# Indirect transfers of a mixture-of-experts stage: fills between them replaced by waits for the one two places ahead

## Chip, cores and metric

The kernel runs on one core of a Trainium2 chip. The metric is the device time of one execution in microseconds (us), taken over several runs. The engines are TensorE (PE), VectorE (DVE), ScalarE (ACT), GpSimd (POOL) and SyncE (SP), which here only issues transfers between memory and on-chip memory.

## What is computed

A vision tower of two layers over 128 images, each cut into 13 x 13 = 169 tokens of 128 channels. All is float32.

```python
h = tok(x)                      # shifted images, layer norm, 8x8 patch convolution: [128, 169, 128]
h = h + attn_L0(layernorm(h))   # 256 neurons, softmax of scale / (distance + 0.1)
h = h + ffn_L0(layernorm(h))    # one matmul on values rounded to fp8
h = h + attn_L1(layernorm(h))   # softmax(x x^T / sqrt(512)) x, within each image
h = h + moe_L1(layernorm(h))
```

The last step is the one that matters here. Each of the N = 21632 tokens picks the 6 best of 64 experts. Every (token, pick) pair gets a place in its expert's list, up to a capacity of 4056 rows:

```python
router_probs = softmax(x @ router_w.T + bias)
topk_p, topk_i = top_k(router_probs, 6)
expert_in[expert, slot] = x_flat[token]             # scatter by expert and slot
hg, hu = expert_in @ w_gate, expert_in @ w_up
expert_out = (silu(hg) * hu) @ w_down
sparse = segment_sum(gate * expert_out, token)      # back to the tokens
return shared_out + sparse
```

## The kernel before

Two blocks run one after the other. `front` does the convolution and the first attention, four image positions at a time, up to about 800 us. `back` does the rest, in three parts.

**Scattering.** A hand-written braid on every engine runs 64 steps over pairs of images (first-layer FFN and attention, parts of kind 'b') beside 43 groups of four 128-token tiles for the router (kind 'r'; the last group has one tile). For each tile DVE writes a row per token into `xr` (the normalised token, the 64 gates, ranks and token number: 226 words, 904 bytes) and six row numbers per token into `idxs`. POOL's `scatter` then issues one indirect transfer per tile and pick, 24 per group and 1014 in all, each of 128 rows from `xr` into the expert lists `xed` in device memory (line 991). `xr` and `idxs` have four slots; before DVE fills a slot again (`scattered`, called from `norm`, whose next instruction is line 1478), it waits on the slot's semaphore `scat[slot]` for the 24 transfers of four groups before. After the last group DVE builds tables of which list each 128-row tile belongs to (`tables_late`, up to line 1687).

**Experts.** SP waits for the tables and for all scattered rows (`scattered_up_to`, line 1081), then loads 270 groups of four 128-row tiles of the lists, one transfer per tile (`load_rows`, line 1061, into the same buffer `xr`), four groups ahead of their reuse. PE transposes them, multiplies by the experts' weights, DVE and ACT do the silu, PE multiplies by the down weights (line 1242), and ACT copies the result times the gate into `yo` (`copy_y`, line 1378). DVE's `pick` computes the destination rows `idxy` (line 1702). Both `yo` and `idxy` have ES = 4 slots and wait on `yo_out[slot]` for the transfers of four groups before. POOL's `spread` issues four indirect transfers per group, 1080 in all, each of 128 rows of 512 bytes from `yo` into `ytk` (line 1003), which holds six partial results per token.

**Sums.** Each of 43 groups loads its six partial results (`load_y`, line 1066, 1536 KB in one transfer) and the shared part, and DVE adds them (`add_up`, from line 1735). Thirty of these groups are woven into the last expert groups, one for every two expert groups; thirteen follow behind the last expert group, after SP's `spread_up_to` (line 1085).

The order on each engine is the program's. POOL has nothing else to do in `back`: first all groups of `scatter`, then all of `spread`, each as a loop over four groups per round with the ends written out. In both, each indirect transfer is followed by a fill of a tile `pace` of 128 x 256 words, which waits for the fill before it (semaphore `paced`); the transfers themselves wait for nothing but their group's data.

Of the kernel before, what the change touches and what calls it, by code (L numbers as in the profile page):

```python
# [21 lines left out]
T = NI * NI  # L22
# [789 lines left out]
def back(nc, io, sb0, sem, bank, wide, c, h1d, h3d, h4d, xed, ytk, out):  # L812
# [28 lines left out]
    zrow = sb("zrow", [128, XW])  # L841
    pace = sb("pace", [128, 256])

# [83 lines left out]
    for name in ("s_wt", "s_c", "s_c2", "s_z", "s_half",  # L927
# [5 lines left out]
                 "th_r", "sa_r", "hs_r", "hst_done", "hsT_r", "sh_done", "h4_r",  # L933
                 "first_v", "first_p", "early_v", "early_p", "late_v", "late_p", "tab_ready", "tail_z", "paced",
                 "xet_done", "xeT_r", "geu_done", "the_r", "ae_r", "hh_r", "ht_done", "hT_r", "dn_done", "gd_r", "idxy_r", "yo_r",
# [5 lines left out]
    h4_out = [sem(f"h4_out{i}") for i in range(2)]  # L941
    scat = [sem(f"scat{i}") for i in range(4)]
    xin_in = [sem(f"xin_in{i}") for i in range(ES)]
    yo_out = [sem(f"yo_out{i}") for i in range(ES)]
    yg_in = [sem(f"yg_in{i}") for i in range(2)]
# [21 lines left out]
    with nc.Block() as block:  # L967
        @block.gpsimd
        def _(p):
# [11 lines left out]
            def scatter(g, slot, rnd):  # L981

                nj = tiles_of(g)
                p.wait_ge(n["row_r"], g + 1)
                p.wait_ge(n["rank_r"], g + 1)
                p.wait_ge(n["base_r"], g + 1)
                p.wait_ge(n["idx_r"], g + 1)
                p.nop(nofuse=True)
                for j in range(nj):
                    for k in range(TOPK):  # L990
                        p.indirect_dma_start(  # L991
                            xed[:, :], bass.IndirectOffsetOnAxis(ap=idxs[:, slot, j, k:k + 1], axis=0),
                            xr[:, slot, j, :], None, bounds_check=ZR - 1, oob_is_err=False).then_inc(scat[slot], 16)
                        after(p, n["paced"], TOPK * TG * g + TOPK * j + k)
                        p.nop(nofuse=True)
                        p.memset(pace[:, :], 0.0).then_inc(n["paced"], 1)  # L996

            def spread(q, slot, rnd):
                p.wait_ge(n["idxy_r"], q + 1)
                p.wait_ge(n["yo_r"], q + 1)  # L1000
                p.nop(nofuse=True)
                for j in range(TG):
                    p.indirect_dma_start(  # L1003
                        ytk[:, :], bass.IndirectOffsetOnAxis(ap=idxy[:, slot, j:j + 1], axis=0),
                        yo[:, slot, j, :], None, bounds_check=128 * NY - 1, oob_is_err=False).then_inc(yo_out[slot], 16)
                    after(p, n["paced"], TOPK * T + TG * q + j)
                    p.nop(nofuse=True)
                    p.memset(pace[:, :], 0.0).then_inc(n["paced"], 1)  # L1008

# [4 lines left out]
        def _(sp):  # L1014
# [64 lines left out]
            def scattered_up_to(groups):  # L1079
                for k in range(4):  # L1080
                    sp.wait_ge(scat[k], 16 * TOPK * sum(tiles_of(g) for g in range(k, groups, 4)))

            def spread_up_to(stop):
                for k in range(ES):
                    sp.wait_ge(yo_out[k], 16 * TG * len(range(k, stop, ES)))

# [210 lines left out]
        def _(a):  # L1297
# [74 lines left out]
            def copy_y(q, slot, rnd):  # L1372
                a.wait_ge(n["dn_done"], q + 1)
                a.wait_ge(n["gd_r"], q + 1)
                if not isinstance(q, int) or q >= ES:
                    a.wait_ge(yo_out[slot], 16 * TG * rnd)
                for j in range(TG):
# [10 lines left out]
        def _(v):  # L1388
# [93 lines left out]
            def scattered(g, slot, rnd):  # L1482

                if not isinstance(g, int) or g >= 4:
                    v.wait_ge(scat[slot], 16 * TOPK * TG * rnd)

# [203 lines left out]
            def pick(q, slot, rnd):  # L1690
# [8 lines left out]
                if not isinstance(q, int) or q >= ES:  # L1699
                    v.wait_ge(yo_out[slot], 16 * TG * rnd)  # L1700
                for j, e in enumerate(experts):
# [106 lines left out]
```

## Time and profile before

| | us |
|---|---|
| median of 3 runs | 4348.85 (4342.15 to 4350.06) |
| the profiled execution | 4342.84 |
| its span, first to last instruction | 4341.0 |
| POOL busy | 3167.8 (73%) |
| PE busy | 2955.3 (68%) |
| DVE busy | 2670.1 (62%) |
| ACT busy | 1516.2 (35%) |

The second part of the page cuts the span into 40 slices of 108.5 us, each digit the busy share in tenths:

```profile
PE   3989888447777777777676215777777777766770
DVE  4588888557888888887886303333333333356654
ACT  2567666423333323232322002333333333333330
POOL 1455555203888888888888876888888888888881
PEclk7799999655555555555555557777777677777775
DMA  4555555221333333332222115443444443378857
```

POOL stands at 8 from the tenth slice, where the first scattering transfer starts, to the last but one. DVE is the busiest of the others until slice 22, then PE. The clock of TensorE is granted at half speed (1.2 GHz) through the scattering and between half and full later. The DMA engines are busiest in the first slices and where the sums are loaded. The chain of work that ended last holds only the last addition, so it says nothing about what comes before.

### The profile page before, as it was taken

To read this page: it belongs to the slowest core of one execution; us is meant where nothing else is said; L and a number is where in the kernel's file an instruction comes from. 1 tells how busy PE (TensorE), PEld (TensorE's weight loads), DVE (VectorE), ACT (ScalarE), POOL (GpSimd) and SP (SyncE) were. 2 spreads that over 40 slices of the span, in tenths; PEclk is the share of its full clock that TensorE was granted. 3 is DMA by queue.
4 is the path that set the end of the run, shared out by engine and by line. 5 is a ranking of instruction groups with operands and counts; after the bars stand their busy time and mean duration, and the time that the engine had idled before them with its cause. 6 is when DMAs were issued, how large, how long until landed. Compare 5 with 4: busy or idle time off the path is not lost. (4 is left out here: it accounts for less than half of the span.)

```text
span 4341.0 us, 75982 instructions
## 1 busy us (share of the span) xinstructions
PE 2955.3 (68%) x14869; PEld 2315.8 (53%) x14870; DVE 2670.1 (62%) x10164; ACT 1516.2 (35%) x3699; POOL 3167.8 (73%) x4427
## 2 busy tenths in 40 slices
PE   3989888447777777777676215777777777766770
PEld 2767677324444445544444204666666666666660
DVE  4588888557888888887886303333333333356654
ACT  2567666423333323232322002333333333333330
POOL 1455555203888888888888876888888888888881
PEclk7799999655555555555555557777777677777775
DMA  4555555221333333332222115443444443378857
GB/s 169 171 195 183 200 179 199 80 54 60 105 111 106 106 104 105 101 96 89 94 85 81 66 64 167 121 126 121 122 125 121 122 124 115 118 244 277 248 169 242
DMA packets 427083, 582.16 MB, mean 134 GB/s; under 512 B 64859, under 2 KB 345595, under 8 KB 415445
## 3 DMA queue, kind: packets, MB, share of 16 engines
q1 hardware_dynamic: 343668, 418.11, 31.1%
q0 software_dynamic: 83232, 162.29, 11.0%
q14 instruction: 150, 1.22, 0.1%
q8 instruction: 33, 0.54, 0.0%
HBM read 299.55 MB, written 306.56 MB: 140 GB/s over the span
## 5 line engine op out<-in xcount | busy, mean ns | idle before, releaser
L991 POOL DMA_INDIRECT xed<-xr,idxs x1014 | 1010.7, 997 | 377.6 <-issue 203.0
L1003 POOL DMA_INDIRECT ytk<-yo,idxy x1080 | 1071.2, 992 | 240.8 <-POOL pace L1008 177.2
L1242 PE MATMUL wide<-wdt,hT 64*128 x2160 | 422.2, 353 | 441.1 <-DVE hT L1720 438.8
L1702 DVE TENSOR_TENSOR idxy<-xr 128x1 int32<-128x1 f32 x1080 | 148.0, 160 | 815.6 <-DMA ytk<-yo,idxy 812.8
L1242 PEld LDWEIGHTS wide<-wdt,hT 64*128 64x128 f32 x2160 | 358.7, 249 | 500.8 <-issue 500.3
L1378 ACT ACTIVATE yo<-wide,gd 128x128 f32<-128x128 f32 x1080 | 308.7, 369 | 763.3 <-PE wide L1242 763.3
L1224 PE MATMUL bank<-wgu,xeT 128*128 x2160 | 405.4, 350 | 0.0
L1224 PEld LDWEIGHTS bank<-wgu,xeT 128*128 128x128 f32 x2160 | 386.2, 268 | 1.2
L537 POOL TENSOR_TENSOR lnr<-rr,scb 128x1024 f32<-128x1024 f32 (+1 forms) x43 | 125.1, 2910 | 352.6 <-ACT rr L631 352.6
L1008 POOL MEMSET pace<- 128x256 f32 x1080 | 358.9, 332 | 0.3
L996 POOL MEMSET pace<- 128x256 f32 x1014 | 349.3, 344 | 0.3
L526 POOL TENSOR_TENSOR weff<-w,gam 128x640 f32<-128x640 f32 x169 | 260.9, 1573 | 85.7 <-POOLq L294 76.9
L1214 PE MATMUL bank<-ident,xr 128*128 128x128 f32 x1080 | 235.0, 359 | 120.3 <-DMA xr<-xed 120.3
L1151 PE MATMUL wide<-xn,e 128*128 128x128 f32 (+3 forms) x1024 | 316.4, 439 | 0.0
L554 PE MATMUL bank<-weff,xs 128*128 128x128 f32 x1690 | 258.4, 306 | 14.3 <-DMA gbx<-gbd 14.3
L1214 PEld LDWEIGHTS bank<-ident,xr 128*128 128x128 f32 x1080 | 188.2, 192 | 127.5 <-issue 120.6
L1363 ACT ACTIVATE xeT<-bank 128x512 f32<-128x512 f32 x270 | 163.1, 604 | 246.7 <-PE bank L1214 245.9
L554 PEld LDWEIGHTS bank<-weff,xs 128*128 128x128 f32 x1690 | 230.6, 214 | 32.4 <-DMA gbx<-gbd 15.2
L1151 PEld LDWEIGHTS wide<-xn,e 128*128 128x128 f32 (+3 forms) x1024 | 178.1, 229 | 121.0 <-issue 118.1
L1233 PE MATMUL wide<-ident,hh 128*64 128x128 f32 x1080 | 230.9, 354 | 0.0
L1140 PE MATMUL bank<-xnT 128*128 128x169 f32 (+1 forms) x512 | 198.2, 514 | 37.5 <-ACT xnT L1307 37.5
L1130 PE MATMUL bank<-ident,xn 128*128 128x128 f32 (+1 forms) x256 | 86.3, 389 | 152.8 <-DVE xn L1451 152.8
(312 smaller groups left out, 5963.8 us busy)
## 6 DMA issues: line engine op xcount, KB each, us to landing
xr<-xed SPq DMA_DIRECT2D x1080, 113.0 KB
ytk<-zeros SPq DMA_DIRECT2D x42, 1536.0 KB, 9.6
yg<-ytk SPq DMA_DIRECT2D x42, 1536.0 KB
xs<-in_xcol SPq DMA_DIRECT2D x42, 1280.0 KB
ytk<-yo,idxy POOLq DMA_INDIRECT x1080
xed<-xr,idxs POOLq DMA_INDIRECT x1014
H<-in_ximg SPq DMA_DIRECT2D x4, 2704.0 KB, 18.0
h1d<-H SPq DMA_DIRECT2D x42, 256.0 KB, 2.0
```

Of the source, the lines that this page charges most:

```text
L526: ins = p.tensor_tensor(weff[:, slot, j, :, :], w5[:, :, :], gam[:, bass.ds(TG * g + j, 1), :].rearrange("p o c -> p (o c)").unsqueeze(2). ...
L554: pe.matmul(dst, xs[:, slot, j, k, :], weff[:, slot, j, k, :], start=(k == 0), stop=False)
L991: p.indirect_dma_start(xed[:, :], bass.IndirectOffsetOnAxis(ap=idxs[:, slot, j, k:k + 1], axis=0), xr[:, slot, j, :], None, bounds_check=Z ...
L996: p.memset(pace[:, :], 0.0).then_inc(n["paced"], 1)
L1003: p.indirect_dma_start(ytk[:, :], bass.IndirectOffsetOnAxis(ap=idxy[:, slot, j:j + 1], axis=0), yo[:, slot, j, :], None, bounds_check=128 ...
L1008: p.memset(pace[:, :], 0.0).then_inc(n["paced"], 1)
L1151: last = pe.matmul(pP[0:m, 256 * i + D * h:256 * i + D * h + D], e[0:m2, i, 128 * h:128 * h + m], xn[0:m2, slot, 2 * i + h2_, :], start=(h ...
L1214: last = pe.transpose(eT_[slot % 2][:, j * 128:(j + 1) * 128], xin[:, slot, j, 0:D], ident[:, :])
L1224: last = pe.matmul(eG[slot % 2][:, j * 128:(j + 1) * 128], xeT[:, slot % 2, j, :], wgu[:, bass.ds(e, 1), :].rearrange("p o f -> p (o f)"), ...
L1233: last = pe.transpose(eH[slot % 2][0:F, j * 128:(j + 1) * 128], hh[:, slot % 2, j, :], ident[:, :])
L1242: last = pe.matmul(eO[slot % 2][:, j * D:(j + 1) * D], hT[:, slot % 2, j, :], wdt[:, bass.ds(e, 1), :].rearrange("p o f -> p (o f)"), star ...
L1378: last = a.activation(yo[:, slot, j, :], eO[slot % 2][:, j * D:(j + 1) * D], ACT.Copy, scale=gd[:, slot, j:j + 1])
```

## The change

The fills of `pace` and their semaphore go. Each slot's semaphore becomes two, one for transfers of even and one for transfers of odd place, and each indirect transfer first waits until the one two places ahead of it has landed, across the border of groups too. So at most two indirect transfers are in flight. Whoever waited for a slot's semaphore waits for both halves.

```diff
-    scat = [sem(f"scat{i}") for i in range(4)]
+    scat = [[sem(f"scat{i}_{m}") for m in range(2)] for i in range(4)]
+    HALFG = TOPK * TG // 2
-    yo_out = [sem(f"yo_out{i}") for i in range(ES)]
+    yo_out = [[sem(f"yo_out{i}_{m}") for m in range(2)] for i in range(ES)]
...
                 for j in range(nj):
                     for k in range(TOPK):
+                        at = (TOPK * j + k) // 2
+                        if at > 0:
+                            p.wait_ge(scat[slot][k % 2], 16 * (HALFG * rnd + at))
+                            p.nop(nofuse=True)
+                        elif not isinstance(g, int) or g > 0:
+                            p.wait_ge(scat[(slot - 1) % 4][k % 2], 16 * HALFG * (rnd + (1 if slot else 0)))
+                            p.nop(nofuse=True)
                         p.indirect_dma_start(
                             xed[:, :], bass.IndirectOffsetOnAxis(ap=idxs[:, slot, j, k:k + 1], axis=0),
-                            xr[:, slot, j, :], None, bounds_check=ZR - 1, oob_is_err=False).then_inc(scat[slot], 16)
-                        after(p, n["paced"], TOPK * TG * g + TOPK * j + k)
-                        p.nop(nofuse=True)
-                        p.memset(pace[:, :], 0.0).then_inc(n["paced"], 1)
+                            xr[:, slot, j, :], None, bounds_check=ZR - 1, oob_is_err=False).then_inc(scat[slot][k % 2], 16)
...
                 for j in range(TG):
+                    if j >= 2:
+                        p.wait_ge(yo_out[slot][j % 2], 16 * (TG // 2 * rnd + 1))
+                        p.nop(nofuse=True)
+                    elif not isinstance(q, int) or q > 0:
+                        p.wait_ge(yo_out[(slot - 1) % ES][j % 2], 16 * (TG // 2 * (rnd + (1 if slot else 0))))
+                        p.nop(nofuse=True)
                     p.indirect_dma_start(
                         ytk[:, :], bass.IndirectOffsetOnAxis(ap=idxy[:, slot, j:j + 1], axis=0),
-                        yo[:, slot, j, :], None, bounds_check=128 * NY - 1, oob_is_err=False).then_inc(yo_out[slot], 16)
-                    after(p, n["paced"], TOPK * T + TG * q + j)
-                    p.nop(nofuse=True)
-                    p.memset(pace[:, :], 0.0).then_inc(n["paced"], 1)
+                        yo[:, slot, j, :], None, bounds_check=128 * NY - 1, oob_is_err=False).then_inc(yo_out[slot][j % 2], 16)
...
             def scattered_up_to(groups):
                 for k in range(4):
-                    sp.wait_ge(scat[k], 16 * TOPK * sum(tiles_of(g) for g in range(k, groups, 4)))
+                    for m in range(2):
+                        sp.wait_ge(scat[k][m], 16 * TOPK // 2 * sum(tiles_of(g) for g in range(k, groups, 4)))
```

`spread_up_to`, `copy_y` on ACT, and `scattered` and `pick` on DVE change in the same way: two waits for half the count.

## Rows read from the trace of the kernel before

**Rows 1.** Page: line, engine, op, tiles, count, busy us, mean ns, idle before.

```profile
L991 POOL DMA_INDIRECT xed<-xr,idxs x1014 | 1010.7, 997 | 377.6 <-issue 203.0
L1003 POOL DMA_INDIRECT ytk<-yo,idxy x1080 | 1071.2, 992 | 240.8 <-POOL pace L1008 177.2
L1008 POOL MEMSET pace<- 128x256 f32 x1080 | 358.9, 332 | 0.3
```

**Rows 2.** Timeline, 3000 to 3003 us: start, us, engine, line, idle before.

```profile
3000.54 0.97 POOL L1003 DMA_INDIRECT ytk<-yo,idxy  x1 [0.17 <-POOL pace L1008]
...
3002.01 0.97 POOL L1003 DMA_INDIRECT ytk<-yo,idxy  x1 [0.17 <-POOL pace L1008]
...
3002.92 0.55 DVE L1702 TENSOR_TENSOR idxy<-xr 128x1 int32<-128x1 f32 x4 [3.52 <-DMA ytk<-yo,idxy]
```

**Rows 3.** Waits of POOL, 1042 to 2593 us: total us, times, longest.

```profile
POOL xed L991 <- issue: 203.0, 9, 182.9
```

**Rows 4.** Waits of DVE over the whole span, the same columns.

```profile
DVE idxy L1702 <- DMA ytk<-yo,idxy: 812.8, 245, 7.9
...
DVE xr L1478 <- DMA xed<-xr,idxs: 58.8, 4, 18.4
```

**Rows 5.** Stretches, L991 or L1003 alone: us, POOL busy (count), clock, DMA, GB/s.

```profile
1042.30:2590.50 1548.20, 1010.03 (x1014) 0.52 0.29 94
...
2665.10:3810.70 1145.60, 752.35 (x776) 0.74 0.41 122
3810.70:4188.40 377.70, 255.28 (x241) 0.72 0.84 259
...
3000.53:4256.00 1255.47, 831.45 (x833) 0.73 0.52 158
```

**Rows 6.** Timeline around the end of the scattering and the first spread groups.

```profile
2439.25 0.97 POOL L991 DMA_INDIRECT xed<-xr,idxs  x1 [0.17 <-POOL pace L996]
...
2441.44 1.47 DVE L1478 TENSOR_SCALAR xr<-h3s,mvd,rc 128x128 f32<-128x128 f32 x4 [15.85 <-DMA xed<-xr,idxs]
...
2510.86 0.21 DVE L1687 CAST ttail<-wide 1x64 int32<-1x64 f32 x1
...
2593.18 20.08 SPq L1061 DMA_DIRECT2D xr<-xed  x32
...
2665.16 0.97 POOL L1003 DMA_INDIRECT ytk<-yo,idxy  x1 [25.65 <-issue]
```

**Rows 7.** Stretches, POOL alone: us, busy (count), clock, DMA share, GB/s.

```profile
3004.50:3005.50 1.00, 0.83 (x2) 1.00 0.73 219
...
2634.00:2638.00 4.00, 3.67 (x6) 0.50 0.75 221
```

**Rows 8.** Timeline beside dense loads: fourth transfer of a group, and its waiter.

```profile
2632.37 0.97 POOL L1003 DMA_INDIRECT ytk<-yo,idxy  x1 [0.16 <-POOL pace L1008]
...
2635.89 0.55 DVE L1702 TENSOR_TENSOR idxy<-xr 128x1 int32<-128x1 f32 x4 [4.33 <-DMA ytk<-yo,idxy]
```

**Rows 9.** Timeline with sums: two groups' fourth transfers, and their waiters.

```profile
3918.57 0.97 POOL L1003 DMA_INDIRECT ytk<-yo,idxy  x1 [0.17 <-POOL pace L1008]
...
3924.42 0.97 POOL L1003 DMA_INDIRECT ytk<-yo,idxy  x1 [0.17 <-POOL pace L1008]
3924.84 0.66 DVE L1702 TENSOR_TENSOR idxy<-xr 128x1 int32<-128x1 f32 x4 [3.46 <-DMA ytk<-yo,idxy]
...
3927.96 0.55 DVE L1702 TENSOR_TENSOR idxy<-xr 128x1 int32<-128x1 f32 x4
```

**Rows 10.** Timeline where POOL had waited for ACT's copies into `yo`.

```profile
3822.06 1.14 ACT L1378 ACTIVATE yo<-wide,gd 128x128 f32<-128x128 f32 x4 [6.41 <-PE wide L1242]
...
3824.03 0.97 POOL L1003 DMA_INDIRECT ytk<-yo,idxy  x1 [0.42 <-POOL pace L1008]
...
3835.19 1.14 ACT L1378 ACTIVATE yo<-wide,gd 128x128 f32<-128x128 f32 x4 [5.91 <-PE wide L1242]
...
3837.23 0.97 POOL L1003 DMA_INDIRECT ytk<-yo,idxy  x1 [0.88 <-POOL pace L1008]
```

More of the change, by code:

```diff
@@ L841, in back @@
     zrow = sb("zrow", [128, XW])
-    pace = sb("pace", [128, 256])
     h3s = sb("h3s", [128, 4, TG, D])
@@ L933, in back @@
                  "th_r", "sa_r", "hs_r", "hst_done", "hsT_r", "sh_done", "h4_r",
-                 "first_v", "first_p", "early_v", "early_p", "late_v", "late_p", "tab_ready", "tail_z", "paced",
+                 "first_v", "first_p", "early_v", "early_p", "late_v", "late_p", "tab_ready", "tail_z",
                  "xet_done", "xeT_r", "geu_done", "the_r", "ae_r", "hh_r", "ht_done", "hT_r", "dn_done", "gd_r", "idxy_r", "yo_r",
@@ L1080, in scattered_up_to @@
                 for k in range(4):
-                    sp.wait_ge(scat[k], 16 * TOPK * sum(tiles_of(g) for g in range(k, groups, 4)))
+                    for m in range(2):
+                        sp.wait_ge(scat[k][m], 16 * TOPK // 2 * sum(tiles_of(g) for g in range(k, groups, 4)))
             def spread_up_to(stop):
                 for k in range(ES):
-                    sp.wait_ge(yo_out[k], 16 * TG * len(range(k, stop, ES)))
+                    for m in range(2):
+                        sp.wait_ge(yo_out[k][m], 16 * TG // 2 * len(range(k, stop, ES)))
             sp.wait_ge(n["tab_ready"], 2)
@@ L1375, in copy_y @@
                 if not isinstance(q, int) or q >= ES:
-                    a.wait_ge(yo_out[slot], 16 * TG * rnd)
+                    for m in range(2):
+                        a.wait_ge(yo_out[slot][m], 16 * TG // 2 * rnd)
                 for j in range(TG):
@@ L1484, in scattered @@
                 if not isinstance(g, int) or g >= 4:
-                    v.wait_ge(scat[slot], 16 * TOPK * TG * rnd)
+                    for m in range(2):
+                        v.wait_ge(scat[slot][m], 16 * HALFG * rnd)
             def choose(g, slot, rnd):
@@ L1699, in pick @@
                 if not isinstance(q, int) or q >= ES:
-                    v.wait_ge(yo_out[slot], 16 * TG * rnd)
+                    for m in range(2):
+                        v.wait_ge(yo_out[slot][m], 16 * TG // 2 * rnd)
                 for j, e in enumerate(experts):
```

## The prediction

> **What bounds the kernel now.** The page's groups of instructions come first. GpSimd (POOL) holds the two indirect transfers: 1014 that scatter routed rows into `xed` (line 991) and 1080 that spread expert outputs into `ytk` (line 1003). Each keeps POOL 0.99 to 1.00 us and is followed by a fill of `pace` [rows 1]. The timeline of POOL then shows the beat: transfer at 3000.54, next one at 3002.01, so 1.46 us, of which 0.97 is the transfer, 0.33 the fill and 0.17 a gap ahead of the next transfer [rows 1, 2].
>
> Is that beat the kernel's beat? The waits say yes from 1042 us on. In the scattering stretch POOL's idle time that is not the gap behind a fill is 203.0 us in 9 pieces, and 182.9 of it lies ahead of the first transfer: some 20 us in 1548 us [rows 3]. In the second half VectorE (DVE) waits 812.8 us, in 245 pieces, before `idxy` for transfers to land [rows 4]. So both stretches last as long as POOL's list: 1014 transfers in 1548.2 us (1.528 each), then, once the first loads are in, 776 in 1145.6 us (1.478) and about 240 in 377.7 us (1.574) while the sums are woven in [rows 5]. The front, up to 1042 us, and the last sums behind the last transfer are untouched.
>
> **The two durations the change brings in.** *Flight*: from a transfer's start to the moment its landing is seen. The page gives no figure, but waiters do. The transfer at 3000.54 is the 248th of 1080 (833 remain from it on [rows 5]), so it ends a group of four; DVE, which waits for that group, starts at 3002.92 [rows 2]: 2.38 us. In the scattering stretch 2439.25 to 2441.44 gives 2.19 [rows 6]. Beside dense loads 2632.37 to 2635.89 gives 3.52 [rows 8]. In the stretch with sums 3918.57 to 3924.84 gives 6.27, and the next group, 3924.42, had landed by 3927.96, at most 3.54 [rows 9].
>
> *Restart*: from the releasing event to the start of an indirect transfer that POOL was held back from. Twice ScalarE's (ACT) `yo` copy came last: it ended at 3822.06 + 1.14 = 3823.20 and POOL started at 3824.03, then 3836.33 and 3837.23 [rows 10]. That is 0.83 and 0.90 us. The code there is the form that the change adds (wait, nop, transfer). The lower bound is the 0.17 us between a fill's end and the next transfer [rows 2], which today is issued while the fill still runs. I take 0.83: it is the same instruction behind the same kind of wait, while the 0.17 case has its issue hidden by the fill. This is the choice on which all hangs.
>
> **The change part by part.** *Removed*: 2094 fills of 0.33 to 0.34 us and gaps of 0.17, and the wait of each fill for the one before. Alone it would be worth up to 0.5 us per transfer. *Added*: a wait for the landing of the transfer two places ahead. Transfers of even and of odd place form two chains; in each, one start follows the other by flight + restart, so POOL's beat becomes (flight + restart)/2 where that exceeds the 0.97 that an issue takes. Queued behind the waiting instruction are only further transfers; who waits for those are DVE (`xr` line 1478, `idxy` line 1702), ACT's `yo` copies and SyncE's `scattered_up_to` and `spread_up_to`. Splitting the semaphores in two gives DVE, ACT and SP one more wait on something already due; I cost it at nothing, under the idle time DVE has there [rows 4], and at 0.05 us a group (some 15 us) if that cover goes. Without fills DVE may run a little faster; nothing of that shows while POOL sets the end.
>
> *Scatter*, 1014 transfers. Quiet: (2.19 + 0.83)/2 = 1.51. Before 2400 us other loads run beside it, so I take a flight of 2.35: 1.59. Against 1.528 that is +0.062 x 1014 = +63 us. Ends: 1.51 gives -18; a flight of 2.6, a third of the way to 3.52, gives 1.715 and +190.
>
> *Spread without sums*, 776 transfers. Quiet: (2.38 + 0.83)/2 = 1.605. But 2.38 is seen only at the end of a group, when the four loads of `xr` are over: within each 5.85 us there is a burst with the DMA engines 0.73 busy, as busy as in the stretch (0.75) where the flight was 3.52 [rows 7]. I let a quarter of the transfers have that flight: 2.665 + 0.83 = 3.495, beat 1.75, so (1.75 - 1.478) x 776 = +211. Ends: none of them, 1.605, +99; half, 2.95 + 0.83 = 3.78, 1.89, +320.
>
> *Spread with sums*, 30 rounds of 8 transfers, 377.7/30 = 12.6 us each. Here some four transfers are in flight at once now (6.27 over 1.574); with two I take the long flight as 5.2 and the short ones as 2.55, between 2.38 and the bound of 3.54: a pair at 5.2 + 0.83 = 6.0 and three at 3.4 make 16.2, so +3.6 x 30 = +108. Ends: nothing, where the sum loads shift into a gap; and 6.27 + 0.83 + 3 x (3.54 + 0.83) = 20.2, +228.
>
> *Rest*: the first 20 transfers of the spread slow down too, but behind them POOL stands idle 25.65 us for loads anyway [rows 6], so 0; the last 44 at the quiet beat, (1.605 - 1.463) x 44 = +6.
>
> Sum: 63 + 211 + 108 + 6 = +388 us on a span of 4341.0, 4729. The profiled execution took 4342.84 and the median of the runs 4348.85, 6 above it, so **4735**. The ends add to +87 (4434) and +744 (5091). What would be late next is nothing new: TensorE, ACT and DVE all wait longer.
>
> **Rivals.** *A, the restart is short, faster.* If the restart is 0.17, the scatter's beat is (2.35 + 0.17)/2 = 1.26, so a group's 24 transfers take 30 us in place of 37, POOL keeps up with DVE, and DVE sets the end. It waited 58.8 us for landings there [rows 4]; its tables, done at 2511.07, would be done at 2452, and SP's first load, now at 2593.18 [rows 6], starts by 2454: -139. The spread's beat is (2.665 + 0.17)/2 = 1.418: -0.06 x 776 = -47. A round of sums takes 5.37 + 3 x 2.72 = 13.5: +28. Total -158: 4190 on the runs' scale. For it speaks 0.17 [rows 2]; against it the two restarts [rows 10]. The point from which it decides: a restart below 0.29 in the spread, below 0.71 in the scatter. The Trainium skill's page Perfetto Trace Analysis, section "DMA Instruction — SWDGE (GPSIMD)", has the sequencer decode such an instruction and push it into a wait queue before its semaphores are met. By that rule the restart would be short and the time near 4190; the two restarts of rows 10 do not agree, and here a nop of its own carries the wait, with the transfer decoded behind it.
>
> *B, the two halves cancel.* At a restart near 0.45 the scatter gains 0.128 x 1014 = 130, the spread loses (1.558 - 1.478) x 776 = 62 and a round of sums takes 5.65 + 3 x 3.0 = 14.65, +62: 4340. Only a value between my two rows gives it.
>
> *C, congestion compounds.* The bursts hit half of the transfers and each round of sums costs the full 20.2 us: 63 + 320 + 228 + 6 = +617, 4965. Against it: with two transfers in flight, fewer queue behind one another than now.
>
> *D, the waits never bind*, since the landing is always seen before POOL is ready. Two beats of 0.97 + 0.17 are 2.28, under the flight of 2.38 [rows 2], so at best they nearly fail to bind; this falls in with A.
>
> **How the numbers follow.** My forecast (restart 0.8 to 0.9) 0.65, C 0.08, A 0.21, B 0.06. The predicted time is that of the first. Its own range is 4430 to 4950. To leave out no more than 2 in 10 the range takes in B and the slower half of A: 4190 to 4950. A measurement of this kernel can tell 0.2% (9 us) from no change. Faster: A and part of B, 0.23. Same: 0.03. Slower: 0.74.
>
> **What would show each step.** Right: POOL's starts in the quiet spread lie 1.6 to 1.8 us apart on average with idle time released by the DMA, the group of DVE's waits on `ytk` grows by hundreds of us, SP's first load of `xr` comes after 2593 us, a round of sums takes about 16 us. Wrong: transfers 1.2 to 1.4 us apart, the first load near 2454; then the restart was misread. If the beat in the quiet spread is 1.6 and not 1.75, the share of disturbed flights was too high; if rounds of sums stay at 12.6, the flights there shorten with fewer in flight.

## The result, and the profile after

The changed kernel takes 5010.11 us (median of 8 runs, 5006.81 to 5018.23) against 4347.06 (8 runs, 4342.15 to 4351.14): 1.1527 times the time before, 95% interval 1.1515 to 1.154. The profiled execution took 5015.59 us, its span is 5013.8 us, 672.8 more than before. The forecast was 4735 with a range up to 4950: slower as forecast, and by far more.

The page of the changed kernel, first the busy times, then line, engine, op, tiles, count, busy us, mean ns and idle time before, then the median from issue to landing:

```profile
PE 3029.5 (60%) x14869; PEld 2370.8 (47%) x14870; DVE 2641.1 (53%) x10164; ACT 1518.5 (30%) x3699; POOL 2485.3 (50%) x2333
...
L998 POOL DMA_INDIRECT xed<-xr,idxs x1014 | 1002.5, 989 | 1078.2 <-DMA xed<-xr,idxs 649.7
L1013 POOL DMA_INDIRECT ytk<-yo,idxy x1080 | 1092.8, 1012 | 893.9 <-issue 436.1
...
ytk<-yo,idxy POOLq DMA_INDIRECT x1080, 2.3
xed<-xr,idxs POOLq DMA_INDIRECT x1014, 2.5
```

The transfers keep POOL as long as they did [rows 1], the fills' 0.33 us are gone, and POOL's share of the span falls from 73% to 50%. The rest of its beat is idle time ahead of the transfers, 1078 and 894 us, part of it waiting for landings and part the 0.30 us that lie between any two transfers (see the experiments).

Waits of POOL and of DVE over the whole span (us in total, times, longest):

```profile
POOL xed L998 <- DMA xed<-xr,idxs: 649.7, 472, 3.9
POOL ytk L1013 <- issue: 436.1, 744, 16.0
POOL xed L998 <- issue: 428.6, 542, 183.2
POOL ytk L1013 <- DMA ytk<-yo,idxy: 424.7, 313, 6.4
...
DVE idxy L1714 <- DMA ytk<-yo,idxy: 1150.9, 265, 10.8
DVE xr L1488 <- DMA xed<-xr,idxs: 468.8, 33, 24.6
```

They answer to [rows 3, 4]. POOL now waits for landings. DVE, one step behind, waits 1151 us ahead of `idxy` where it was 813, and 469 ahead of `xr` where it was 59, so POOL's list still sets both stretches, and more tightly.

The stretches (us, POOL busy and count, clock, DMA share, GB/s) show where the 673 us lie. The first two rows have the first 815 scattering transfers, beside the braid, and the other 198; then come the spread without sums and with sums:

```profile
1043.21:2608.65 1565.44, 807.63 (x815) 0.51 0.25 80
2608.65:2939.80 331.15, 193.89 (x198) 0.50 0.18 57
...
3016.01:4284.04 1268.03, 753.69 (x776) 0.71 0.37 111
4284.04:4859.55 575.51, 275.44 (x240) 0.66 0.56 169
```

Transfer by transfer, from start to start, and with the same cuts in both kernels (the kernel before from its timeline; its whole stretches are in [rows 5]):

| stretch | transfers | before, us (beat) | after, us (beat) | more |
|---|---|---|---|---|
| scatter beside the braid | 815 | 1252 (1.536) | 1565 (1.921) | +313 |
| last scatter | 198 | 296 (1.495) | 331 (1.672) | +35 |
| spread without sums | 775 | 1145.5 (1.478) | 1264.8 (1.632) | +119 |
| spread with sums | 240 | 377.7 (1.574) | 577.4 (2.406) | +200 |
| tail | 43 | 66.6 | 68.3 | +2 |

These are +669 of 673. The scatter lost most, 348 us, though the forecast gave it +63. The row "spread without sums" counts 775 steps, one fewer than the stretch above; a "beat" is the mean time from one start to the next.

The quiet beat, on the timeline of POOL in the spread (start, us, engine, line, idle before and its releaser):

```profile
3501.44 0.97 POOL L1013 DMA_INDIRECT ytk<-yo,idxy  x1 [0.32 <-issue]
3503.22 0.97 POOL L1013 DMA_INDIRECT ytk<-yo,idxy  x1 [0.81 <-DMA ytk<-yo,idxy]
3504.50 0.97 POOL L1013 DMA_INDIRECT ytk<-yo,idxy  x1 [0.31 <-issue]
3506.50 0.97 POOL L1013 DMA_INDIRECT ytk<-yo,idxy  x1 [1.02 <-DMA ytk<-yo,idxy]
```

The two chains run in pairs. The first of a pair waits for a landing (0.81, 1.02 us); the second finds its landing seen while the first was being issued, and follows after 0.97 + 0.31. A pair takes 3.28 us (3503.22 to 3506.50) where [rows 2] have two starts in 2.94.

In the scatter, POOL's timeline and that of SP's transfer queue side by side, beside the braid's loads and stores:

```profile
1517.55 0.97 POOL L998 DMA_INDIRECT xed<-xr,idxs  x1 [1.04 <-DMA xed<-xr,idxs]
1518.84 0.97 POOL L998 DMA_INDIRECT xed<-xr,idxs  x1 [0.31 <-issue]
1522.07 0.97 POOL L998 DMA_INDIRECT xed<-xr,idxs  x1 [2.26 <-DMA xed<-xr,idxs]
...
1527.11 0.97 POOL L998 DMA_INDIRECT xed<-xr,idxs  x1 [0.30 <-issue]
1531.47 0.99 POOL L998 DMA_INDIRECT xed<-xr,idxs  x1 [3.39 <-DMA xed<-xr,idxs]
```

```profile
1517.35 0.40 SPq L1025 DMA_DIRECT2D h1s<-h1d  x1
1517.94 0.28 SPq L1026 DMA_DIRECT2D h1s<-h1d  x1
1525.21 0.40 SPq L1031 DMA_DIRECT2D h3d<-h  x1
1525.79 0.28 SPq L1032 DMA_DIRECT2D h3d<-h  x1
1526.16 0.52 SPq L1057 DMA_DIRECT2D h4d<-h  x1
1527.04 0.39 SPq L1050 DMA_DIRECT2D h3s<-h3d  x1
```

After the load of `h1s` the next pair waits 2.26 us, after the four transfers from 1525.21 on 3.39 us, where the usual wait is 1.0. With two transfers in flight each such delay goes straight into POOL's beat. Such delays are common beside the braid: the time from a start to the one two places on has a median of 3.42 us there and exceeds 4.35 us (3.52 + 0.83, the long flight of [rows 8] and a restart) in 27% of cases; in the quiet spread the median is 3.15 and 2% exceed 4.35.

What hangs on the end of the scatter answers to [rows 6]: SP's first load of the lists starts 3 us behind the last scattering transfer (2939.82), 349.7 us later than before.

```profile
2942.83 20.23 SPq L1068 DMA_DIRECT2D xr<-xed  x32
```

### The profile page after: what moved, and what is told of

It reads as the page before. It is cut to its first block and busy times, and to the rows that moved or that the text cites. A ratio compares the mean times of both kernels' runs of the same rounds, so it can differ in the third digit from the quotient of the medians.

```text
span 5013.8 us, 72828 instructions
## 1 busy us (share of the span) xinstructions
PE 3029.5 (60%) x14869; PEld 2370.8 (47%) x14870; DVE 2641.1 (53%) x10164; ACT 1518.5 (30%) x3699; POOL 2485.3 (50%) x2333
## 3 DMA queue, kind: packets, MB, share of 16 engines
q0 software_dynamic: 83232, 162.29, 9.6%
## 5 line engine op out<-in xcount | busy, mean ns | idle before, releaser
L1013 POOL DMA_INDIRECT ytk<-yo,idxy x1080 | 1092.8, 1012 | 893.9 <-issue 436.1
L1251 PE MATMUL wide<-wdt,hT 64*128 x2160 | 437.3, 362 | 717.6 <-DVE hT L1732 717.6
L1251 PEld LDWEIGHTS wide<-wdt,hT 64*128 64x128 f32 x2160 | 371.8, 257 | 778.8 <-issue 776.7
L1233 PE MATMUL bank<-wgu,xeT 128*128 x2160 | 422.2, 361 | 0.0
L1233 PEld LDWEIGHTS bank<-wgu,xeT 128*128 128x128 f32 x2160 | 405.0, 279 | 0.4
L1488 DVE TENSOR_SCALAR xr<-h3s,mvd,rc 128x128 f32<-128x128 f32 x169 | 47.6, 364 | 469.3 <-DMA xed<-xr,idxs 468.8
L1168 PE MATMUL wide<-ident,xr 128*128 128x128 f32 x169 | 46.0, 426 | 393.7 <-DVE h L1589 393.7
L1242 PE MATMUL wide<-ident,hh 128*64 128x128 f32 x1080 | 241.2, 366 | 0.0
L1344 ACT ACTIVATE x4T<-wide 128x512 f32<-128x512 f32 (+1 forms) x43 | 25.4, 590 | 711.8 <-PE wide L1168 711.8
```

What stands on the lines that cost most here:

```text
L1013: p.indirect_dma_start(ytk[:, :], bass.IndirectOffsetOnAxis(ap=idxy[:, slot, j:j + 1], axis=0), yo[:, slot, j, :], None, bounds_check=128 ...
L1233: last = pe.matmul(eG[slot % 2][:, j * 128:(j + 1) * 128], xeT[:, slot % 2, j, :], wgu[:, bass.ds(e, 1), :].rearrange("p o f -> p (o f)"), ...
L1242: last = pe.transpose(eH[slot % 2][0:F, j * 128:(j + 1) * 128], hh[:, slot % 2, j, :], ident[:, :])
L1251: last = pe.matmul(eO[slot % 2][:, j * D:(j + 1) * D], hT[:, slot % 2, j, :], wdt[:, bass.ds(e, 1), :].rearrange("p o f -> p (o f)"), star ...
```

## Experiments

Stage times below are from start to start of the same transfers as in the table.

**Each half alone.** The forecast sums a scatter term and a spread term. Two kernels take one each; the other stage keeps its fills.

```diff
# e_scat_only: scatter as in the changed kernel, spread as before
# e_spread_only: scatter as before, spread as in the changed kernel
```

> Only the scattering transfers wait two places ahead; the spread keeps its fills and the waits it had. Theory F (a transfer restarts when the one two ahead has landed, so the beat is half of flight plus restart, and flights grow beside other transfers): the scatter ends as in the changed kernel, near 2940 us in place of 2590, the spread takes its old 1645 us, so 4347 + 350 = 4697, from 4680 to 4715. Rival theory C (the two halves are coupled, the slow spread is partly a consequence of the late scatter, or the other way round): a sum with the run of the spread alone that misses 663 us by more than 30.

> Only the spreading transfers wait two places ahead; the scatter keeps its fills. Theory F: first to last spread transfer takes 1967 us in place of 1645, so 4347 + 322 = 4669, from 4650 to 4690, and together with the run of the scatter alone 663 us. Theory C: the two losses add to something else.

Measured: the scatter alone 4728.21 us (ratio 1.0869, 1.0851 to 1.0887), the spread alone 4680.17 (1.0756, 1.0738 to 1.0774). The first is above its range (4680 to 4715), the second inside (4650 to 4690). The losses, 381 and 333, sum to 714 against 663 for both, so the sign named for coupled halves, a sum off by more than 30, did come. The stages say otherwise: the one left with its fills keeps its time. In the first kernel the spread takes 1145.1 us without sums and 384 with them, where it was 1145.5 and 378; in the second the scatter takes 1254 and 296, where it was 1252 and 296. What is larger is the changed stage itself: a scatter of 1594 + 334 in the first kernel where the changed one takes 1565 + 331, and a spread of 1273 + 579 in the second where it takes 1265 + 577. To these differences the last experiment comes back; their cause stays open. The scatter is the larger half in any case.

**More in flight, or no limit.** If the limit of two costs the time and not the wait as an instruction, a wait for the one four places ahead is nearly free. The second kernel has neither fill nor wait.

```diff
-                        at = (TOPK * j + k) // 2
+                        at, m = divmod(TOPK * j + k, 4)
                         if at > 0:
-                            p.wait_ge(scat[slot][k % 2], 16 * (HALFG * rnd + at))
+                            p.wait_ge(scat[slot][m], 16 * (6 * rnd + at))
                             p.nop(nofuse=True)
...
# e_free: the same, with no wait and no nop ahead of the indirect transfers
```

> No fills, and each transfer waits for the one four places ahead, in both parts. Theory F: half of the quiet flight plus restart (3.24 us) over four places is 0.81, under the 0.97 that an issue takes, so the waits hardly bind in quiet stretches: beat 1.0 to 1.2, the scatter then ends with VectorE near 2455 us (-139), the quiet spread gains 776 x 0.3 = 230, sums little: about 3970, from 3900 to 4100. Rival theory R (every wait in front of a transfer costs its restart of 0.8 whether it had to wait or not, on top of the issue): beat 0.97 + 0.8 = 1.8 as now, and 5000 us.

> No fills and no waits between transfers. Theory F: the beat is the issue alone, 0.97 to 1.1 us, the scatter is set by VectorE, and the time is within 30 us of the run with four places, about 3950. Rival theory Q (the fills hold back a queue that otherwise slows everything: with many transfers in flight each issue is held up by descriptors that have not been taken): transfers of POOL longer than 1 us on average and a time above 4100, up to that of before.

Measured: four in flight 4143.99 us (0.9528, 0.9512 to 0.9544), no limit 4086.51 (0.94, 0.9384 to 0.9416). Both beat the kernel before. The timeline of POOL in the kernel with four, in the quiet spread:

```profile
3002.03 0.98 POOL L1013 DMA_INDIRECT ytk<-yo,idxy  x1 [0.30 <-issue]
3003.31 0.97 POOL L1013 DMA_INDIRECT ytk<-yo,idxy  x1 [0.30 <-ACT yo L1388]
3004.59 0.97 POOL L1013 DMA_INDIRECT ytk<-yo,idxy  x1 [0.30 <-DMA ytk<-yo,idxy]
```

and the same stage without any wait:

```profile
3001.17 0.97 POOL L999 DMA_INDIRECT ytk<-yo,idxy  x1 [0.30 <-issue]
3002.44 0.97 POOL L999 DMA_INDIRECT ytk<-yo,idxy  x1 [0.30 <-issue]
```

A wait that is met in time costs nothing that shows: 1.28 us from start to start with and without it. It also shows that back-to-back transfers need 0.97 + 0.30 = 1.27, so a fill of 0.33 with its 0.17 cost only 0.19 of its 0.50 us; the remainder lay in a gap that is there anyway. I had expected about 3970 (at most 4100) and 3950; both are missed from above. The rivals fall too: the waits do not bring 5000 us, and without a limit the transfers do not grow (994 and 1003 ns on average). Two things took the difference. The floor is 1.27 and not the 1.0 to 1.2, or 0.97 to 1.1, that I expected. And in the scatter POOL has to wait for DVE again and again, as its waits in the kernel without a limit show (1042 to 2514 us):

```profile
POOL xed L990 <- DVE xr L1566: 162.9, 18, 39.2
```

1014 transfers at 1.276 would take 1294 us; the scatter takes 1473, with 163 us of it behind DVE's rows in `xr`. The last of these waits ends at 2322.63, ahead of the last 150 transfers; from there POOL works off its own list, (2514.18 - 2322.63)/149 = 1.286 us each. DVE's tables are done at 2460.14, near rival A's 2452, but SP's first load starts only at 2517.12, behind the last transfer. So rival A's -139 was too much even for a short restart: with no waits at all the first load comes 76 us earlier than before. With four in flight the scatter ends at 2513.74, the same. The 57 us between the two kernels lie almost all in the spread with sums, 417 us against 364.

**Is it SP's traffic beside the scatter that makes the pairs late?** One pair of kernels adds two stores of 256 KB per router group (512 KB more traffic in each of 43 groups), to the changed kernel and to the one before.

```diff
+                for x in range(2):
+                    sp.dma_start(h5d[x, bass.ds(TG * 128 * g, nj * 128), :].rearrange("(j p) d -> p j d", p=128),
+                                 ones[:, :].unsqueeze(1).to_broadcast([128, nj, 128])).then_inc(h5_out, 16)
```

> The changed kernel with twice the h4 stores' traffic added in the scatter: behind each store of a group SyncE sends two more of 256 KB each from a constant tile to a scratch array (the output stays the reference's). Theory F (the scatter is slow because flights last longer beside the braid's loads and stores): 512 KB more per group hit one or two pairs of each of 42 groups with 2 to 3.5 us: +85 to +150 us, so 5095 to 5160. Rival theory E (flights are as in quiet stretches, and the extra time comes from POOL's side: restarts, its port, its code): within 15 us of the changed kernel, 5010.

> The kernel before with the same two added stores per group. Both theories: nothing waits for flights there until VectorE meets a full slot, so within 15 us of 4347. If it grows as much as the changed kernel does, the added stores cost something else (SyncE's queue, the braid) and the pair of runs says nothing of flights.

Measured: 5071.39 us (1.1671, 1.1651 to 1.169), 61 more than the changed kernel, and 4347.48 (0.9997, 0.9987 to 1.0007). The size is below what I expected (85 to 150). Some of the 61 is in the wrong place besides: the scatter grew by 36 + 10 us, the quiet spread, which has no added traffic, by 14. And the sign is weak evidence by itself: four other kernels with the limit of two, with no traffic added, have scatters of 1915 to 1928 us where the changed one has 1896 (last experiment). Against those the added stores cost only 15 to 27 us.

The other pair goes the opposite way and shrinks the braid's own transfers to one partition: loads of `h1` and stores of `h3` from the third pair of images on, loads of `h3s` from the fifth group on. So most of the braid's data is left out and later images repeat the first; the output is not the reference's. The number of all transfers and the engines' work stay, and the indirect transfers still make 83232 packets.

```diff
-                sp.dma_start(h1s[:, slot, 0:4:2, :], src[0:HALF[0]]).then_inc(h1_in[slot], 16)
+                a, b = HALF if isinstance(g, int) and g < 2 else (1, 1)
+                sp.dma_start(h1s[0:a, slot, 0:4:2, :], src[0:a]).then_inc(h1_in[slot], 16)
...
```

> The changed kernel with most of SyncE's traffic taken out of the scatter: from the third pair of images on h1 is loaded and h3 stored for one partition only, and from the fifth group on h3 is loaded for one partition only, so three of four parts of the braid's bytes go (some 33 of 44 MB) and later images repeat the first; the number of transfers, their semaphores and all engine work stay. Not the reference's output. Theory F (flights grow beside the braid's traffic): transfers 1 to 816 fall from 1.92 us each to at most 1.72, so 160 us or more, 4850 or less. Rival theory E (the engines' own work, VectorE's port above all, slows POOL in the braid): they stay at 1.90 or more, 5000.

> The same traffic taken out of the kernel before, with its fills. Both theories: the scatter's beat there does not hang on flights, 1.53 stays, and the time is within 20 us of 4347. A gain of more than that would mean that the traffic held up VectorE or SyncE, and would have to be taken off the gain of the other run.

Measured: 4871.6 us (1.1215, 1.119 to 1.124) and 4347.33 (0.9996, 0.9986 to 1.0005). The stretches with the changed limit, first 815 and last 198 transfers of the scatter:

```profile
1037.43:2453.70 1416.27, 804.96 (x815) 0.52 0.21 70
2453.70:2783.17 329.47, 193.44 (x198) 0.50 0.16 54
```

The first 815 went from 1565 to 1416 us, a beat of 1.738; the last 198, beside which the braid is nearly over (13 of SP's transfers), stayed (329 against 331). This was the cleanest test: less traffic gives back 149 us under the limit of two and nothing under the fills. I had expected a beat of at most 1.72 and 4850 or less; 1.738 and 4871.6 just miss both, and the rival's 1.90 (the engines' own work slows POOL) is far off. What is left above the last 198's beat is (1.738 - 1.664) x 815 = 60 us, beside loads and stores that still run, if small.

**Are the woven sums the cause of the 200 us?** With `NS = 0` no sum is woven in; all 43 follow behind the last expert group. This moves both the 1.5 MB loads and DVE's additions.

```diff
-NS = min(GSTEPS[0][1], (NQ - SUMS) // EVERY)
+NS = 0
```

> The changed kernel with no sums woven into the expert groups: all 43 follow behind the last spread transfer. Theory F (long flights beside the 1.5 MB loads of the sums): transfers 797 to 1036 go from 2.41 us each to that of the stretch before, 1.63 to 1.66, -180 us; the 30 groups of sums moved behind cost 6 to 6.5 us each, +185, so about 5015, from 4990 to 5045. Rival theory G (VectorE's additions, which hold POOL's port and delay idxy, slow that stretch): the same order of gain in the beat, but the same gain also in the kernel before, so that the pair of runs differs by no more than now, 663 us.

> The same move in the kernel before. Theory F: transfers 797 to 1036 go from 1.574 to 1.48, -23 us, and the moved sums cost +185: 4510, from 4490 to 4530, so the difference between the two kernels shrinks from 663 to about 505. Theory G: the difference stays at 663.

Measured: 5052.3 us (1.1626, 1.1603 to 1.1649) and 4516.46 (1.0384, 1.0366 to 1.0402). The 240 transfers that had sums beside them, with the limit of two:

```profile
4309.43:4703.49 394.06, 232.78 (x240) 0.69 0.34 91
```

and with the fills:

```profile
3818.42:4172.78 354.36, 233.07 (x240) 0.73 0.37 101
```

Without the sums these transfers take 394 us in place of 577, and with the fills 354 in place of 378. So the sums cost the limited kernel 183 us and the one before 23: 160 of the 200 are due to them, 40 to the quiet beat (1.642 against 1.477). The limit's whole price falls from 663 to 536 us, where I had expected about 505; the two times themselves, expected at 4990 to 5045 and 4490 to 4530, came out at 5052.3 and 4516.46.

The timeline of the stretch with sums in the changed kernel, POOL, then SP's queue and DVE:

```profile
4381.72 2.49 POOL L1013 DMA_INDIRECT ytk<-yo,idxy  x1 [5.39 <-DMA ytk<-yo,idxy]
...
4394.45 0.97 POOL L1013 DMA_INDIRECT ytk<-yo,idxy  x1 [0.40 <-issue]
4401.47 2.43 POOL L1013 DMA_INDIRECT ytk<-yo,idxy  x1 [6.05 <-DMA ytk<-yo,idxy]
```

```profile
4391.83 0.33 SPq L1073 DMA_DIRECT2D yg<-ytk  x1
4401.31 1.75 DVE L1747 TENSOR_TENSOR yg<-yg 128x1536 f32<-128x1536 f32 x1
```

The load of `yg` goes out at 4391.83, and the pair behind it waits 6.05 us. The next transfer itself keeps POOL for 2.43 us in place of 0.97, but this goes with DVE's addition and not with the load: the addition of 128 x 1536 runs from 4401.31 to 4403.06 beside it. Of the 29 transfers of this stretch that keep POOL over 1.2 us, 27 overlap such an addition, as do all 26 in the kernel before; with the sums late none is over 0.98. What the transfers of the stretch take above 0.97 us adds up to 43 us in the changed kernel and 22 in the one before. So the 23 us of the kernel before are about what the additions do, and of the 183 in the changed kernel some 43 (an estimate, if all of it enters the beat) belong to them and some 140 to landings that come later. Rival theory G, the additions, thus has a share, but the smaller one.

**One in flight.** If the flight shortens with fewer in flight, one at a time should take less than twice the beat of two; if it is the transfer's own, exactly twice.

```diff
-                        at, m = divmod(TOPK * j + k, 2)
+                        at, m = divmod(TOPK * j + k, 1)
...
```

> No fills, and each transfer waits for the one just ahead: one in flight. Its beat is flight plus restart themselves. Theory F with the flights read before the change: 2.38 + 0.83 = 3.21 us in the spread without sums and 2.19 + 0.83 = 3.02 in the last 198 scatter transfers. If two in flight lengthen each other's flight, the changed kernel's 2 x 1.63 = 3.26 and 2 x 1.67 = 3.34 are above these; rival theory L (the flight of a scatter transfer is simply longer than the 2.19 read at the end of a group, since its rows are 904 bytes): 3.3 in the scatter with one in flight too. In the braid 816 x 3.5 to 3.8.

Measured in one execution: 8336.18 us. POOL's timeline:

```profile
5507.17 0.97 POOL L1013 DMA_INDIRECT ytk<-yo,idxy  x1 [2.10 <-DMA ytk<-yo,idxy]
5510.23 0.97 POOL L1013 DMA_INDIRECT ytk<-yo,idxy  x1 [2.10 <-DMA ytk<-yo,idxy]
...
5517.17 0.97 POOL L1013 DMA_INDIRECT ytk<-yo,idxy  x1 [2.90 <-DMA ytk<-yo,idxy]
```

Flight and restart together have a median of 3.07 us in the quiet spread (2.90 at the least) and a mean of 3.272. Twice the beat of two in flight is 2 x 1.632 = 3.264: the same. So the 3.21 and 3.02 that I expected from the flights read before the change were both below the means (3.272 and, in the last scatter, 3.256), and two in flight do not make each other's flight much longer. Rival theory L, 3.3 us in the scatter whatever is in flight, fits; that the rows' 904 bytes are the reason is not shown. The stretches beside traffic:

| stretch | one in flight | two, per pair | more than quiet, in all: one | two |
|---|---|---|---|---|
| scatter beside the braid | 3.516 | 3.842 | 212 us | 203 us |
| last scatter (its quiet beat) | 3.256 | 3.344 | | |
| spread with sums | 3.860 | 4.812 | 141 us | 186 us |

The third and fourth columns are, for one in flight, (3.516 - 3.256) x 815 and 926.5 - 240 x 3.272, and for two (1.921 - 1.672) x 815 and 577.4 - 240 x 1.632. Beside the braid the excess is nearly the same sum whether one or two are in flight, although one in flight spreads it over twice the time. This speaks for a loss that goes with the number of the other transfers, which is the same in both, and not with the share of time they fill: each load or store holds up the indirect transfers in flight for a time, and a program with nothing queued behind them loses that time once. It agrees with the rows beside the loads of `h1s` and `yg` above, but the stop itself was not measured apart. In the row with sums some 40 us of each excess are DVE's additions.

**Is the restart the wait's form?** Rival A rested on a restart of 0.17 us, against which I set that a nop carries the wait here. Both loops of POOL are written out in full (in a loop the threshold is a register's value), once with the nop, once without it, meant to put the wait on the transfer itself.

```diff
# e_unroll_nop
-            pipeline(p, 0, GR, [(0, scatter)], 4)
-            pipeline(p, 0, NQ, [(0, spread)], ES)
+            for g in range(GR):
+                scatter(g, g % 4, g // 4)
+            for q in range(NQ):
+                spread(q, q % ES, q // ES)
# e_unroll_fused: that, and
-                            p.nop(nofuse=True)
```

> Control for the next run: the changed kernel with POOL's two loops written out, so that each wait is for a constant; wait, nop and transfer stay three instructions. Theory F: near the changed kernel, 4980 to 5020 (the restart at each loop end, 2.4 us every four groups, goes).

> As the control, but without the nops, so that the transfer itself carries the wait. Theory N (the restart of 0.83 us is the transfer's decoding, which a nop ahead of it keeps behind the wait; carried by the transfer, the wait is met with the decoding done): restart 0.1 to 0.3, a quiet pair in 2.5 to 2.7 in place of 3.24, beat at or near the floor of 1.28, so in all about 500 us less than the control, 4350 to 4550. Rival theory S (the restart lies between the met wait and the first descriptor whatever carries the wait): the control's time within 30 us.

Measured: 5056.79 (1.1636, 1.1616 to 1.1655) and 5011.03 (1.1526, 1.1507 to 1.1545). Neither expectation is met in full: the control is above its 4980 to 5020, and the kernel without nops lies 46 us below the control, where 4350 to 4550 or the control's time within 30 us were expected. It takes what the changed one takes, to 0.02%, and the quiet beat is 1.632 as well. Its first spread transfer had POOL idle for 18.33 us ahead of it, so nothing hides its restart. ACT:

```profile
2963.78 1.14 ACT L1386 ACTIVATE yo<-wide,gd 128x128 f32<-128x128 f32 x4 [1.07 <-PE wide L1249]
```

POOL:

```profile
2965.76 0.97 POOL L1009 DMA_INDIRECT ytk<-yo,idxy  x1 [18.33 <-ACT yo L1386]
```

2965.76 - 2964.92 = 0.84 us, and at the same place of the changed kernel 0.83 (a copy of 1.14 from 2957.22, POOL at 2959.19). But at this place the two kernels have the same form: the wait for `yo` is carried by the nop at the head of the group, which stayed in both. What the missing nops change is seen behind the landings. From the last update of the semaphore waited for to the start of the transfer, the trace has in the spread a median of 0.83 us with the nop (324 waits met late in the changed kernel) and 0.78 without it (434). So the nop accounts for 0.05 us, and the rest of the restart is there without it.

This isn't the wait on the transfer itself, though. The call of an indirect transfer puts a register move of its own ahead of it:

```profile
L1009 POOLq MOVE  x4: 29/29/29, 3642.5 to 3647.2; - x4
```

In the trace it is this move that carries the wait once the nop is gone; the transfer starts 0.76 us behind the move. Whether a transfer that carries its own wait restarts faster, theory N, was therefore not tested.

**What the program's layout does.** The same code of the scatter takes up to 31 us longer from kernel to kernel. The last kernel is the changed one with the tile `pace` kept and never used.

```diff
+    pace = sb("pace", [128, 256])
```

> The changed kernel with the tile of 128 x 256 words of the fills still allocated and never used, so that all later tiles lie 1 KB higher. Theory P (kernels with the same scatter ended it between 2940 and 2973 us because of where tiles lie): scatter near 2970 and 5040. Rival theory T (it is the phase between POOL's chain and SyncE's bursts, which any small shift draws anew): anything from 5000 to 5040, not tied to the tile.

Measured: 5050.27 us (1.1629, 1.16 to 1.1658), 40 more than without the tile, and the intervals do not touch. The scatter takes 1584 + 334 us (+19 and +3), the quiet spread 1273.6 (+9), the sums 578 as before. That is near the 1594 + 334 of the kernel with the scatter alone, which keeps the tile too, and the 1273 of the kernel with the spread alone. But kernels without the tile show such times too: loops written out with nop (1582 + 334 and 1282.8), the sums late (1587 + 334 and 1272.0). The quiet spread, whose transfers and traffic are the same in all kernels with the limit of two, takes 1264.5 and 1264.8 us in two of them (the changed and the fused one) and 1272 to 1283 in six. So the tile isn't shown to be the cause, and what picks the level is open. The one expectation named 5040 and the other at most 5040, so the run does not decide between them. The kernel before showed none of it (4347.48, 4347.33 with added and with shrunk traffic). The 50 us by which the two halves' losses exceed their joint effect are of this size and kind, and so may be 33 to 45 of the 61 us of the added stores (14 in the quiet spread, 19 to 31 in the scatter).

## Why the prediction was wrong

**What held.** The mechanism: POOL's list sets both stretches before and after, its beat becomes (flight + restart)/2, the waits for landings replace the fills, and nothing new binds. The choice on which all hung, a restart of 0.83, held: 0.83 and 0.84 us after long idle time, and a median of 0.83 behind the landings, 0.78 without the nop. So rival A fell, and B with it. The prediction set against this choice the order that the Trainium skill gives (Perfetto Trace Analysis, "DMA Instruction — SWDGE (GPSIMD)"), decoding and the wait queue ahead of the semaphores. A short restart was my conclusion from that order; no run here shows a transfer that waits in that way, since in the one meant to, the register move ahead of it carries the wait.

**What failed: the scatter's term.** "Before 2400 us other loads run beside it, so I take a flight of 2.35: 1.59." The measured beat of the first 815 is 1.921, so flight and restart are 3.84 per pair and the flight, less 0.83, is 3.01. The last 198 show 3.34, a flight of 2.51. Against +63 with ends of -18 and +190 the term measured +348, far outside its own ends. I had read the flight in the scatter at one place, 2439 us, where the braid's traffic was nearly over, and added 0.16 for the rest. That was a guess where 80% of the transfers lie. The DMA share of the stretch, only 0.29 [rows 5], gave no warning: low share isn't low disturbance. The experiments say that this traffic cost at least 149 us of it (shrunk braid) and about 200 by the excess over the last scatter. The rest is the quiet beat itself, which was put at 1.51 and measured 1.672 in the last 198: (1.672 - 1.51) x 1013 = 164 us. With the quiet end of the forecast, -18, and the 203 us beside the braid that makes 349. The 2.19 us from 2439.25 to 2441.44 was no typical flight; one in flight gives 3.256 - 0.83 = 2.43 there.

**The sums' term was half of what it is.** +108 forecast, +200 measured, within its ends (0 to +228). "With two I take the long flight as 5.2": a round measured 577.4/30 = 19.2 us, not 16.2. The worked-out upper end, 20.2, which kept the flight of 6.27, was close. What one in flight shows in the stretch with sums, 4.7 us lost per round (141/30) against 6.2 with two (186/30), gives the idea that long flights shorten with fewer in flight a little weight, not more. The term also left out that DVE's additions lengthen transfers, some 43 us with two in flight where it was 22 before.

**The quiet spread's term was too large.** +211 forecast, +119 measured (99 to 320 were its ends). The beat is 1.632 where I had 1.75, that is a flight of 2.43: "I let a quarter of the transfers have that flight" of 3.52. Nearly none had: 2% of the starts two places apart exceed 3.52 + 0.83 = 4.35 us. The prediction named this outcome: a beat of 1.6 meant that the share of disturbed flights was too high. The same reasoning, bursts make long flights, was applied too strongly here and too weakly in the scatter, where 27% exceed 4.35 us. Of 673 measured against 388 forecast the scatter's miss is 285, the sums' 92, the spread's -92; that the last two cancel is luck.

**The range.** The sum of my upper ends was 5091 and would have held 5010; I cut the range at 4950 because case C, for which the bursts of the spread and the sums had to compound, was given 0.08. C gave 4965, close to the measured time, but by other terms: it kept the scatter at +63 and put +320 on the quiet spread. A case in which the scatter is the place of the congestion was missing.

**Not tried.** Whether a sum load's stop depends on its size, and which part of a load or store (its packets, or its queue) stops the indirect transfers; how fast a transfer that carries its own wait restarts; and why the same stage takes one of two times some 1% apart.

## What to carry to other kernels

A limit on transfers in flight turns every delay of a landing into time: with two in flight the beat is half of flight + restart (3.26 us here), with four the same waits cost 57 us (4144 against 4087), nearly all of it beside the loads of the sums. Before putting a wait on a landing, measure the flight where most of the transfers lie and beside what runs there, from a waiter at each stage; one reading in a quiet place set the scatter's term wrong by 285 us. And look for what a filler instruction truly costs by the beat without it: here 0.19 us of its 0.50, as 0.30 lay between transfers anyway; dropping the fills with no wait put in takes 6% off the kernel.

## What the runs showed of the hardware

- Indirect transfers of 128 rows back to back start 1.27 to 1.28 us apart: 0.97 of issue and 0.30 idle. A small instruction between them fits into most of that gap.
- After a wait met late, 0.83 to 0.84 us pass before the transfer starts where a nop carries the wait, and 0.78 where the register move ahead of the transfer does. A wait met while the transfer before is still being issued costs nothing (0.30, as without).
- From a transfer's start to the start that waited for its landing pass 3.27 us on average in the quiet spread with one in flight (median 3.07, least 2.90), and 3.26 with two.
- A load or store from SP's queue holds up an indirect transfer in flight: 2.26 and 3.39 us of wait in place of 1.0 beside the braid, 5.4 to 6.1 behind a load of 1.5 MB. With the fills, adding to or shrinking the traffic beside the scatter changed the median by less than 0.05% (the intervals reach 0.14%).
- A transfer issued beside VectorE's addition of 128 x 1536 keeps POOL up to 2.5 us in place of 0.97: 27 of the 29 long ones in the changed kernel and 26 of 26 before overlap one.
